# Fewer weight tiles split ahead of the second FFN tile's silu: six instead of eight

## The chip, the cores and the metric

The kernel runs on all 8 cores of one Trainium2 chip, one batch element of x on each. The cores share nothing but the chip's memory. The metric is the device time of the slowest core, in microseconds (us).

## The reference

```
x = L0_attn_x                                    # (8, 512, 512) float32
xn = layernorm(x)
q, k, v = rope(xn @ Wq.T), rope(xn @ Wk.T), xn @ Wv.T         # 16 heads of 128
y = softmax(causal(q @ k.T * scale)) @ v
attn = (y / 3.0) @ Wo.T
g = (xn @ gate_w.T) * gate_s                     # gate_w, up_w: (1408, 512), values -1, 0, 1
u = (xn @ up_w.T) * up_s
ffn = ((silu(g) * u) @ down_w.T) * down_s        # down_w: (512, 1408), values -1, 0, 1
return x + attn + ffn
```

## The kernel before

**Products in parts.** Every fp32 operand of TensorE is kept as a rounded high part and a remainder, the low part; a product is then two or three matmuls (`products`). A weight tile of 128x512 passes through three hands: SyncE loads it into one of 5 staging buffers (`w_stage`, unit u in buffer u % 5), ScalarE copies it rounded to its place (the high part), and VectorE or GpSimd subtracts this from the staged tile (the low part). The last step frees the staging buffer: the load of unit u waits for the low part of unit u-5. So each engine's order of splits is also an order of loads. This work is called splitting a weight tile below.

**Order of the work.** There are 97 units (weight tiles), numbered 0 to 96: those of q, k, v and o, then for each of the 11 FFN tiles j = 0 to 10 its gate, up and down tile (units 64 + 3j to 66 + 3j). The kernel has no scheduler: every engine runs an order written out by hand, and semaphores alone tie them. `split_points` decides during which step of attention a unit is split. The last 13 units, 84 to 96, have places that come free only when attention has ended, and form the point `TAIL`. Their low parts alternate: even units on GpSimd, odd units on VectorE.

**The FFN.** TensorE computes a tile j as gate (8 matmuls here, as the ternary weights have no low part), up (8), and down of the tile before it (8), which needs that tile's hidden values in SBUF. ScalarE applies silu to the gate bank as soon as it is full; VectorE multiplies it with the up bank (`gated`, L969); ScalarE copies the high part of the hidden values out (L716) and VectorE the low part (L938), for which `down` waits on TensorE:

```
def wait_hidden(j):
    wait_unit("down", j, 0)
    pe.wait_ge(hid_lo, j + 1)
```

The first FFN tile is done inside the last head of attention. For tiles 1 to 4 ScalarE and VectorE then run `gate` and `split_hidden` (or `gated` and `split_hidden`), the splits that `tail_units(j)` names, and two size measurements of low parts (`low_part_size`, L730 on ScalarE, L869 on VectorE). `tail_units(0)` stands ahead of tile 1. After tile 4 the sizes of all 33 FFN weights are in, VectorE reduces them to a flag, TensorE sums it (`count_low_parts`, L561), and a branch picks the matmuls of tiles 5 to 10 and their down products.

Banks: gate and up of even tiles are `p_q` and `p_k`, those of odd tiles `p_v` and `p_o`; `down` accumulates in the three `p_sc` banks and `p_y`.

Of the kernel before, what the change touches and what calls it, by code (L numbers as in the profile page):

```python
# [189 lines left out]
def share(items, part, parts):  # L190

    return items[part * len(items) // parts:(part + 1) * len(items) // parts]

TAIL_FIRST = 8


def tail_units(j):

    units = units_at(TAIL)
    if j < J_EARLY:
        return units[:TAIL_FIRST]
    return share(units[TAIL_FIRST:], j - J_EARLY, J_FIRST - 1 - J_EARLY)

# [948 lines left out]
```

## Time and profile before

| | |
|---|---|
| three runs | 338.73, 339.68 and 383.57 us, median 339.68 us |
| profiled execution, its own time | 337.89 us |
| span of its slowest cores (2 and 5) | 335.7 us |
| spans of its eight cores | 333.6 to 335.7 us |
| mean granted TensorE clock of the cores | 0.986 to 0.999 |

The times of the trace are microseconds from the start of a core's span, durations and starts of instructions. PE is TensorE, PEld its weight loads, DVE VectorE, ACT ScalarE, POOL GpSimd, SP SyncE. The profiled execution's own time is 2.2 us above the span of its slowest core.

### The profile page before, as it was taken

What the parts mean: (1) busy time and instruction counts of PE and PEld (TensorE: products, weight loads), DVE (VectorE), ACT (ScalarE), POOL (GpSimd) and SP (SyncE); (2) the same over time, 40 slices, a digit from 0 to 9 for tenths busy, and PEclk for the clock granted to TensorE, in tenths of its full rate; (3) what the DMA queues carried; (4) which work ended last, traced back from release to release, by engine and by line L of the source; (5) the groups of instructions that cost most, each with busy time, mean ns of one, the idle gap of its engine ahead of it and who ended that gap; (6) DMA issues with size and microseconds to landing.
All of it is one profiled execution on the core that took longest, in us unless ns stands there. A gap on an engine that the chain in (4) does not pass through costs nothing.

```text
span 335.7 us, 4824 instructions; the slowest of 8 cores (333.6 to 335.7 us)
## 1 busy us (share of the span) xinstructions
PE 324.5 (97%) x1617; PEld 275.2 (82%) x1617; DVE 217.0 (65%) x459; ACT 210.6 (63%) x457; POOL 171.6 (51%) x177
## 2 busy tenths in 40 slices
PE   6899999999999999999999999999999997999994
PEld 5688888888888888888888888888888876878883
DVE  3956767578666665758474646779899963651334
ACT  2358677779857565778474648698888765742220
POOL 1634655556975353586644545788977543110003
PEclk9599999999999999999999999999999999999998
DMA  7951320112741202036402020438647367000003
GB/s 183 284 134 34 96 64 0 63 64 62 158 103 54 64 2 62 31 96 131 121 0 62 4 62 19 138 112 173 136 126 191 108 165 189 0 0 0 2 0 129
DMA packets 15881, 28.72 MB, mean 86 GB/s; under 512 B 1904, under 2 KB 2032, under 8 KB 15856
## 3 DMA queue, kind: packets, MB, share of 16 engines
q1 hardware_dynamic: 15856, 28.40, 31.9%
q8 instruction: 15, 0.25, 0.4%
q14 instruction: 10, 0.08, 0.1%
HBM read 27.34 MB, written 1.05 MB: 85 GB/s over the span
## 4 chain that ended last, share of the span: by engine, by line
PE 79%; issue 11%; DMA 4%; DVE 2%; POOL 2%; ACT 1%; POOLq 0%; SPq 0%; DVEq 0%; ACTq 0%
PE p_q L216 14%; PE p_k L216 14%; PE p_v L216 13%; PE p_o L216 11%; PE p_sc L481 9%; PE p_y L511 9%; PE p_sc L493 5%; DMA w_stage<-in_w 2%; PE p_y L441 2%; DMA acc<-in_x 1%; PE p_y L216 1%; PE p_v L441 1%; POOL w_ring L798 1%; POOL acc L846 1%; DVE probs L901 1%
## 5 line engine op out<-in xcount | busy, mean ns | idle before, releaser
L798 POOL TENSOR_TENSOR w_ring<-w_stage,w_ring 128x512 fp32r<-128x512 f32 x60 | 77.0, 1303 | 56.9 <-ACT w_ring L662 56.9
L816 POOL TENSOR_TENSOR swap<-swap,sin 64x512 f32<-64x512 f32 x32 | 41.6, 1300 | 30.2 <-ACT swap L672 30.0
L662 ACT ACTIVATE w_ring<-w_stage 128x512 fp32r<-128x512 f32 x85 | 49.1, 629 | 11.7 <-DMA w_stage<-in_w 11.5
L216 PE MATMUL p_q<-xt,w_ring 128*128 128x512 f32 x216 | 52.5, 391 | 0.0
L216 PE MATMUL p_k<-xt,w_ring 128*128 128x512 f32 x216 | 52.1, 389 | 0.0
L682 ACT ACTIVATE probs<-probs,neg_max 128x512 f32<-128x512 f32 (+1 forms) x64 | 35.2, 553 | 26.1 <-DVE neg_max L917 26.1
L811 POOL TENSOR_SCALAR probs<-probs,inv_sum 128x512 f32<-128x512 f32 (+1 forms) x64 | 36.8, 593 | 28.2 <-DVE inv_sum L924 28.2
L917 DVE CUSTOM_DVE_ANT_0 probs<-p_sc,mask 128x512 f32<-128x512 f32 (+1 forms) x64 | 28.9, 489 | 30.3 <-PE p_sc L481 28.6
L216 PEld LDWEIGHTS p_k<-xt,w_ring 128*128 128x128 f32 x216 | 40.5, 188 | 8.4
L216 PEld LDWEIGHTS p_q<-xt,w_ring 128*128 128x128 f32 x216 | 39.5, 188 | 7.8 <-issue 0.2
L216 PE MATMUL p_v<-w_ring,xt 128*128 128x512 f32 x156 | 38.8, 397 | 0.0
L216 PE MATMUL p_o<-w_ring,y 128*128 128x512 f32 x156 | 38.1, 393 | 0.0
L511 PEld LDWEIGHTS p_y<-probs_t,v 128*128 128x128 f32 x192 | 30.6, 189 | 3.2
L481 PE MATMUL p_sc<-qk 128*128 128x512 f32 (+2 forms) x192 | 33.2, 322 | 0.0
L511 PE MATMUL p_y<-probs_t,v 128*128 128x512 f32 (+2 forms) x192 | 33.0, 321 | 0.0
L216 PEld LDWEIGHTS p_o<-w_ring,y 128*128 128x128 f32 x156 | 28.5, 188 | 5.5
L216 PEld LDWEIGHTS p_v<-w_ring,xt 128*128 128x128 f32 x156 | 28.4, 188 | 5.5
L481 PEld LDWEIGHTS p_sc<-qk 128*128 128x128 f32 x192 | 30.1, 189 | 2.9 <-DVE qk L938 0.3
L938 DVE TENSOR_TENSOR probs_t<-p_sc,probs_t 128x512 fp32r<-128x512 f32 (+1 forms) x48 | 27.0, 589 | 0.0
L853 DVE TENSOR_TENSOR w_ring<-w_stage,w_ring 128x512 fp32r<-128x512 f32 x25 | 22.9, 919 | 4.0 <-ACT w_ring L662 4.0
L690 ACT ACTIVATE probs_t<-p_sc 128x512 fp32r<-128x512 f32 (+1 forms) x48 | 23.5, 534 | 0.6 <-PE p_sc L493 0.2
L928 DVE TENSOR_TENSOR p_q<-p_q,cos 64x512 f32<-64x512 f32 x16 | 11.1, 691 | 19.2 <-ACT swap L672 19.1
(127 smaller groups left out, 472.8 us busy)
## 6 DMA issues: line engine op xcount, KB each, us to landing
w_stage<-in_w SPq DMA_DIRECT2D x97, 256.0 KB, 3.1
acc<-in_x SPq DMA_DIRECT2D x4, 256.0 KB, 5.5
out<-acc SPq DMA_DIRECT2D x4, 256.0 KB, 2.7
mask<-in_const SPq DMA_DIRECT2D x1, 256.0 KB, 4.4
down_s<-in_down_s SPq DMA_DIRECT2D x1, 256.0 KB, 4.3
cos<-in_const SPq DMA_DIRECT2D x1, 128.0 KB, 3.7
sin<-in_const SPq DMA_DIRECT2D x1, 128.0 KB, 4.2
ident<-in_const SPq DMA_DIRECT2D x1, 64.0 KB, 2.3
```

What stands on the lines that cost most here:

```text
L216: mm = pe.matmul(out, w(a), x(b), start=start and i == 0, stop=stop and i == len(passes) - 1)
L481: mm = pe.matmul(p_sc[bank][:, at:at + width], qk[:, 0, q_part, i * P:(i + 1) * P], qk[:, 1, k_part, 0:width], start=q_part == LO, stop=k_ ...
L511: mm = pe.matmul(p_y[:, j * P:], v[:, g % 2, v_part, j, h * DH:(h + 1) * DH], probs_t[:, p_part, cols], start=j == first and v_part == LO, ...
L662: nc.scalar.activation(w_part(u, HI), stage[:, u % STAGES], ACT.Copy).then_inc(w_hi, 1)
L682: nc.scalar.activation(probs[:, cols], probs[:, cols], ACT.Exp, bias=neg_max[:, r:r + 1], scale=-1.0, accum_out=row_sum[:, r:r + 1]).then_ ...
L690: nc.scalar.activation(probs_t[:, HI, cols], p_sc[bank][:, 0:width], ACT.Copy).then_inc(pt_hi, 1)
L798: nc.gpsimd.tensor_tensor(w_part(u, LO), stage[:, u % STAGES], w_part(u, HI).bitcast(F32), ALU.subtract).then_inc(w_lo["pool"], 1)
L811: nc.gpsimd.tensor_scalar(probs[:, cols], probs[:, cols], inv_sum[:, r:r + 1], 1.0, ALU.mult, ALU.mult).then_inc(prob_done, 1)
L816: nc.gpsimd.tensor_tensor(swap[0:2 * ROT, c], swap[0:2 * ROT, c], sin[:], ALU.mult).then_inc(qk_sin[c], 1)
L853: nc.vector.tensor_tensor(w_part(u, LO), stage[:, u % STAGES], w_part(u, HI).bitcast(F32), ALU.subtract).then_inc(w_lo["dve"], 1)
L917: nc.vector.tensor_tensor_reduce(out=probs[:, score_cols(i)], in0=p_sc[bank][:, at:at + width], in1=mask[:, T - width:], scale=-SCALE, sca ...
L938: nc.vector.tensor_tensor(to, bank, hi.bitcast(F32), ALU.subtract).then_inc(signal, 1)
```

## The change

The constant that cuts the list of the last 13 weight tiles goes from 8 to 6:

```
-TAIL_FIRST = 8
+TAIL_FIRST = 6
```

`tail_units` gives the rest out evenly over the FFN tiles 1 to 4: five units as 1, 1, 1, 2 before, seven units as 1, 2, 2, 2 now.

| split after | before | now |
|---|---|---|
| attention, ahead of tile 1 | 84 to 91 | 84 to 89 |
| tile 1 | 92 | 90 |
| tile 2 | 93 | 91, 92 |
| tile 3 | 94 | 93, 94 |
| tile 4 | 95, 96 | 95, 96 |

The order of the units, the engine of each low part, the loads, GpSimd's and SyncE's programs and TensorE's program stay as they are.

On ScalarE, ahead of tile 1: the last rows are the high parts of units 84 to 91 (places in probs_t, v and the ring); `swap<-p_v` is tile 1's silu and `y<-p_o` its hidden high part.

```order
 L662 ACTIVATE probs_t<-w_stage 128x512 x2
 L662 ACTIVATE v<-w_stage 128x512 x4
-L662 ACTIVATE w_ring<-w_stage 128x512 x2
 L705 ACTIVATE swap<-p_v,gu_s 128x512
 L716 ACTIVATE y<-p_o 128x512
```

The two copies of units 90 and 91 no longer stand between the copy of unit 89 and the silu of tile 1.

On ScalarE, after the hidden high parts of tiles 2 (`y<-p_k`) and 3 (`y<-p_o`):

```order
 L705 ACTIVATE swap<-p_q,gu_s 128x512
 L716 ACTIVATE y<-p_k 128x512
-L662 ACTIVATE w_ring<-w_stage 128x512
+L662 ACTIVATE w_ring<-w_stage 128x512 x2
 L730 ACTIVATE mask,lo_size<-v 128x512 x2
 L705 ACTIVATE swap<-p_v,gu_s 128x512
 L716 ACTIVATE y<-p_o 128x512
-L662 ACTIVATE w_ring<-w_stage 128x512
+L662 ACTIVATE w_ring<-w_stage 128x512 x2
 L730 ACTIVATE mask,lo_size<-w_ring 128x512 x2
 L705 ACTIVATE swap<-p_q,gu_s 128x512
```

Each of these two tiles now has two copies ahead of the next tile's silu, where it had one.

On VectorE, ahead of tile 1: the low parts of units 85 (probs_t), 87 and 89 (v) and 91 (the ring), then the product and the hidden low part of tile 1.

```order
 L853 TENSOR_TENSOR probs_t<-w_stage,probs_t 128x512
 L853 TENSOR_TENSOR v<-w_stage,v 128x512 x2
-L853 TENSOR_TENSOR w_ring<-w_stage,w_ring 128x512
 L969 SCALAR_TENSOR_TENSOR p_o<-p_o,gu_s,swap 128x512
 L938 TENSOR_TENSOR y<-p_o,y 128x512
```

The low part of unit 91 no longer stands ahead of tile 1's product; on this engine it comes after tile 2's hidden low part, and that of unit 93 moves from there to after tile 3's.

## Rows read from the trace of the kernel before

**Rows 1.** First part of the page, the slowest core, core 2.

```profile
PE 324.5 (97%) x1617; PEld 275.2 (82%) x1617; DVE 217.0 (65%) x459; ACT 210.6 (63%) x457; POOL 171.6 (51%) x177
```

**Rows 2.** Timeline, TensorE of core 2: start, duration, line, tile; [idle before, releaser].

```profile
276.64 1.98 PE L216 MATMUL p_q<-xt,v 128*128 128x512 f32 x8
278.46 1.97 PE L216 MATMUL p_k<-xt,v 128*128 128x512 f32 x8
282.49 2.37 PE L216 MATMUL p_sc<-w_ring,y 128*128 128x512 f32 x6 [2.06 <-DVE y L938]
...
287.81 1.98 PE L216 MATMUL p_o<-xt,w_ring 128*128 128x512 f32 x8
...
295.06 1.52 PE L216 MATMUL p_sc<-w_ring,y 128*128 128x512 f32 x6
...
298.69 1.98 PE L216 MATMUL p_o<-xt,w_ring 128*128 128x512 f32 x8
```

**Rows 3.** Timeline, ScalarE of core 2.

```profile
273.87 0.63 ACT L662 ACTIVATE v<-w_stage 128x512 fp32r<-128x512 f32 x1 [0.91 <-DMA w_stage<-in_w]
277.76 1.28 ACT L662 ACTIVATE w_ring<-w_stage 128x512 fp32r<-128x512 f32 x2 [3.26 <-DMA w_stage<-in_w]
278.95 0.67 ACT L705 ACTIVATE swap<-p_v,gu_s 128x512 f32<-128x512 f32 x1
...
283.47 0.67 ACT L705 ACTIVATE swap<-p_q,gu_s 128x512 f32<-128x512 f32 x1
```

**Rows 4.** Timeline, VectorE of core 2, then one row of GpSimd.

```profile
279.08 1.24 DVE L853 TENSOR_TENSOR w_ring<-w_stage,w_ring 128x512 fp32r<-128x512 f32 x1 [3.85 <-ACT w_ring L662]
280.24 0.75 DVE L969 SCALAR_TENSOR_TENSOR p_o<-p_o,gu_s,swap 128x512 f32<-128x512 f32 x1
281.65 0.69 DVE L938 TENSOR_TENSOR y<-p_o,y 128x512 fp32r<-128x512 f32 x1 [0.66 <-ACT y L716]
...
286.20 0.68 DVE L853 TENSOR_TENSOR w_ring<-w_stage,w_ring 128x512 fp32r<-128x512 f32 x1
...
278.47 1.30 POOL L798 TENSOR_TENSOR w_ring<-w_stage,w_ring 128x512 fp32r<-128x512 f32 x1 [4.09 <-ACT w_ring L662]
```

**Rows 5.** Busy time by stretch, core 2; the third number from the end is the granted clock.

```profile
280.00:285.50 5.50, 3.44 (x10) 2.39 (x10) 3.03 (x5) 3.56 (x9) 1.29 (x1) 0.78 0.28 95
```

**Rows 6.** Timeline, TensorE: the same wait on cores 1, 4 and 5, then core 5's next up.

```profile
281.91 1.63 PE L216 MATMUL p_sc<-w_ring,y 128*128 128x512 f32 x6 [0.68 <-DVE y L938]
...
283.23 1.61 PE L216 MATMUL p_sc<-w_ring,y 128*128 128x512 f32 x6 [1.61 <-DVE y L938]
...
283.44 1.61 PE L216 MATMUL p_sc<-w_ring,y 128*128 128x512 f32 x6 [1.75 <-DVE y L938]
...
287.16 1.98 PE L216 MATMUL p_o<-xt,w_ring 128*128 128x512 f32 x8
```

**Rows 7.** Spans of the cores, with their mean granted clock.

```profile
core 2: 335.7 us, clock 0.993
...
core 4: 335.6 us, clock 0.992
core 5: 335.7 us, clock 0.987
```

**Rows 8.** Timeline, core 2, from tile 3's full up bank to its hidden values.

```profile
289.89 0.76 DVE L969 SCALAR_TENSOR_TENSOR p_o<-p_o,gu_s,swap 128x512 f32<-128x512 f32 x1 [1.82 <-PE p_o L216]
...
291.32 0.69 DVE L938 TENSOR_TENSOR y<-p_o,y 128x512 fp32r<-128x512 f32 x1 [0.67 <-ACT y L716]
```

**Rows 9.** Loads of weight tiles issued from 262 to 300, core 2, to landing.

```profile
DMA to landing us min/median/max: 2.4/3.2/5.5
```

**Rows 10.** Timeline, core 2, the last size, tile 5's silu and the flag.

```profile
299.23 0.63 ACT L730 ACTIVATE mask<-w_ring 128x512 f32<-128x512 f32 x1 [0.86 <-POOL w_ring L798]
...
299.86 0.67 ACT L705 ACTIVATE swap<-p_v,gu_s 128x512 f32<-128x512 f32 x1
...
300.59 0.19 PE L561 MATMUL p_q<-ones,lo_any 128*1 128x1 f32 x2
```

## The prediction

> **What bounds the kernel now.** I read the page's busy times first: TensorE is busy for 324.5 of 335.7 us [rows 1], so nothing can pay that doesn't take idle time or slow matmuls from TensorE. Then its timeline from the end of attention on. It is unbroken but for one place: down of tile 1 starts at 282.49, 2.06 us after the up bank of tile 2 is full, released by VectorE's hidden low part [rows 2]. From there to the end it runs without a pause, so what is won at this place is won at the end of the span.
>
> Who is late there? Followed back by the rows: the hidden low part (L938) starts at 281.65, released by ScalarE's copy (L716), that one stands behind VectorE's product (L969, 280.24), behind both tile 1's silu (278.95 to 279.62) and VectorE's own low part of unit 91, which ends at 280.32 [rows 3, 4]. The silu had its bank full at 274.8 and stands behind the copies of units 90 and 91, which began at 277.76 after 3.26 us of waiting for their loads [rows 3]. ScalarE had finished unit 89 at 274.50. So the FFN chain waits for two weight tiles that TensorE first uses in tiles 8 and 9.
>
> After the pause the matmuls of core 2 are also slow: over 280.0 to 285.5 the granted clock is 0.78 [rows 5], a mix of the two levels 2.4 and 1.2 GHz; before the fall TensorE had been idle for the 2.06 us.
>
> **The cost of the pause, core by core.** By starts, since ends are modelled. Core 2: from the start of up (p_k) to the start of down (p_sc) 282.49 - 278.46 = 4.03 us, where eight matmuls at the full clock take 278.46 - 276.64 = 1.82; the pause costs 2.21. From down to the next up bank (p_o) 287.81 - 282.49 = 5.32, where the same stretch two tiles on takes 298.69 - 295.06 = 3.63; the clock costs 1.69. Together 3.90 us [rows 2]. Core 5: it idles 1.75, and down to up is 287.16 - 283.44 = 3.72, 0.09 over 3.63; on core 2 the bracketed idle is 0.15 less than the loss by starts, so core 5 loses 1.75 + 0.15 + 0.09 = 2.0. Core 4 loses 1.61 + 0.24 = 1.85, core 1 the least of all, 0.68 + 0.24 = 0.9 [rows 6]. The other four lie between cores 1 and 5 or level with 5. Only core 2 had the slower clock there.
>
> **What the change does to it.** Units 90 and 91 leave ScalarE's queue ahead of the silu, unit 91 leaves VectorE's ahead of the product. Call the start of tile 1's gate T; it is two banks of 1.82 before tile 2's gate at 276.64, so 273.0 on core 2 [rows 2], and the up bank is full near T + 3.7. ScalarE ends unit 89 at 274.50 = T + 1.5 and can start the silu when the gate bank is full, T + 1.9, done by T + 2.6: before the up bank. The product then starts with the full up bank, and the hidden low part is out 2.2 us after it, as tile 3 shows, where the up bank was full at about 289.8 and L938 ended at 292.01 [rows 8]. That is T + 5.9. TensorE asks for it at T + 7.3, when tile 2's gate and up are through. The pause goes wholly, with 1.4 us to spare; the slow clock behind it on core 2 should go too.
>
> **What is late next.** From the end of the hidden copy (281.65) to silu 2 (283.47) ScalarE took one weight copy and two sizes, 1.8 us; a pair of copies takes 1.2 (277.76 to 278.95), so one more copy costs 0.6 [rows 3, 4]. By tiles:
> - Tile 1: ScalarE ends its hidden copy at T + 5.1, copies unit 90 (landed by 277.76 = T + 4.8 [rows 3]), takes two sizes, and has silu 2 done at about T + 7.7. The up bank of tile 2 is full at T + 7.3: the product is 0.4 late, but down 2 comes only at T + 12.7, against T + 10. Cost 0.
> - Tile 2: one more copy on ScalarE (+0.6). Units 91 and 92 and the sizes end at about T + 11.6, silu 3 at T + 12.3, up bank 3 full at T + 12.7. Cost 0, with 0.4 us to spare, and 3.6 more until down 3 is due. VectorE has the low part of 91 and two sizes from T + 9.7 to T + 11.5. Cost 0, cover 1.2 us.
> - Tile 3: again +0.6 on ScalarE; silu 4 is done at T + 17.4, up bank 4 full at T + 18.1. Cost 0.
> - Tile 4 has the same work as before. This tile decides: silu 5 ends at 300.53 and the flag matmul starts at 300.59, while TensorE is through with up 5 at about 300.5 [rows 2, 10]. The chain from up bank 4 over two copies, GpSimd's low part of 96, its size and silu 5 is exactly as long as TensorE's own, so a delay there costs TensorE one for one. It is unchanged in length, and starts from the same event: cost 0.
> - Loads: the load of 95 waits for the low part of 90, on GpSimd now at about T + 7 instead of 279.77 = T + 6.8; the load of 96 for the low part of 91, at T + 10.5 instead of 280.32 = T + 7.3. With the longest landing of 5.5 us [rows 9] unit 96 is there by T + 16; ScalarE wants it at T + 20. Cost 0, cover 4 us. Loads 90 to 94 are issued as before.
>
> **A rule on a shared port.** The low part of unit 91 took 1.24 us beside GpSimd's low part of unit 90 (278.47 to 279.77), and 0.68 where GpSimd was still [rows 4]. The Trainium skill, page "SBUF — State Buffer", section "Who interferes with whom", says that a VectorE instruction with two SBUF inputs and a GpSimd instruction that reads SBUF exclude each other, the later one waiting out the earlier. By that rule the 0.68 begin at 279.77 and end at 280.45; the trace has 280.32 and so agrees within 0.13. By row and rule alike the meeting may return as 91 beside 92 in tile 2, where it lengthens VectorE's 1.8 us by 0.56 (row) or up to 1.3 (rule) against a cover of 1.2 and then 3.6: nothing either way.
>
> **The sum.** Each core's span less its loss: core 2 335.7 - 3.9 = 331.8, core 5 335.7 - 2.0 = 333.7, core 4 335.6 - 1.85 = 333.75 [rows 7], core 1 and the others end lower. The slowest core is then at 333.7: 2.0 us, 0.6%, less than 335.7. The profiled execution would take 337.89 - 2.0 = 335.9 us. The median of the runs, 339.68, lies 1.8 above the profiled one; carried over, 337.7 us. It lies between the bounds of the unknown part: 0.9 us (the core with the smallest pause is the slowest) and 3.9 us (the slowest cores have the slow clock, as core 2). I take 2.0, as two of the three slowest cores show it. A measurement here tells about 2% from no change, 6.8 us; the whole stake is less.
>
> **Rivals.**
> - The larger gain. In the timed runs the pause is often followed by the slow clock on the slowest core, and all of it goes: 3.9 us, 335.8. For it: core 2 was tied for slowest with it. Against: one core of eight had it. Chance 0.2.
> - The pause stays, or comes back a tile later: unit 89's load, with the loads of all cores running at once, or a copy pair in tile 2 puts the silu late. Gain 0 to 0.9, 338.8 to 339.7. For it: ScalarE waits 0.91 us for unit 89's load [rows 3] and landing varies by 3 us [rows 9]. Against: unit 89 may be 2.9 us later than it was before TensorE waits (1.5 to the up bank's product, 1.4 more to down). That the change does not take the two tiles off the chain at all belongs here. Chance 0.2.
> - Slower. The load of unit 96 is issued about 3.2 us later relative to T, and everything behind it (copy, low part, size 32, silu 5, flag) has no cover at all in tile 4. If it lands more than 9.5 us after its issue instead of at most 5.5, each further us costs one; over 11.5 it eats the 2.0 won, and at 13 the kernel is at about 341.2. For it: a load's issue-to-landing doubles when loads queue. Against: then no other load is queued on this core. Chance 0.04.
>
> The forecast itself, a gain of about 1.2 to 2.8 us: 0.56.
>
> **Range and chances.** The larger gain and my forecast reach from 335.8 to 338.5; the medians of this kernel scatter by about half of 338.73 to 339.68 besides. To leave out no more than 2 in 10 it takes in the core-1 bound, 338.8, with 1 us of scatter, and goes 0.6 below 335.8: 335.2 to 339.8. Faster by over 2% needs 6.8 us, more than any core loses: 0.02. Slower by over 2%: 0.03. Within 2%: 0.95.
>
> **What the profile after would show.** Right: on ScalarE silu 1 directly behind unit 89, starting with the full gate bank; down 1 on TensorE without idle before it on every core, and no granted clock under 1 near 280; up to down in 1.8 us; the flag matmul within 0.1 us of the end of up 5; the slowest span near 333.7. Wrong: idle before down 1, 2 or 3, or before the down of tile 4 and the flag, or a lower clock in some other stretch of the FFN.

## The result and the profile after

The changed kernel takes 336.08 us (median of four runs, 335.93 to 336.68), the kernel before 339.69 in the same comparison. The ratio is 0.990, 95% interval 0.9875 to 0.9926: 3.4 us less, by the interval 2.5 to 4.2. (The two medians lie 3.6 us apart.) Two later comparisons gave 0.9914 (0.9885 to 0.9944) and 0.9911 (0.9886 to 0.9937), 2.9 and 3.0 us. The profiled execution took 336.18 us against 337.89, only 1.7 us less. Comparisons here leave out disturbed runs, as that of 383.57 us.

The slowest core of the profile is now core 6. Its TensorE answers to [rows 2]; the columns are start, duration, line, tile:

```profile
275.76 1.98 PE L216 MATMUL p_o<-xt,w_ring 128*128 128x512 f32 x8
277.58 1.98 PE L216 MATMUL p_q<-xt,v 128*128 128x512 f32 x8
279.39 1.98 PE L216 MATMUL p_k<-xt,v 128*128 128x512 f32 x8
281.20 1.52 PE L216 MATMUL p_sc<-w_ring,y 128*128 128x512 f32 x6
282.56 0.62 PE L216 MATMUL p_y<-w_ring,y 128*128 128x512 f32 x2
283.02 1.98 PE L216 MATMUL p_v<-xt,v 128*128 128x512 f32 x8
284.83 1.98 PE L216 MATMUL p_o<-xt,w_ring 128*128 128x512 f32 x8
```

From up of tile 2 (p_k) to down of tile 1 (p_sc) are 1.81 us, from down to the next up (p_o) 3.63, and no row has a bracket with idle time. The other seven cores show no idle there either.

The next lines show the engines behind it on core 6 and answer to [rows 3, 4, 8]. They are ScalarE's silu of tile 1, VectorE's product, ScalarE's and VectorE's hidden parts, then unit 90's copy (L662) and GpSimd's low part of it:

```profile
275.97 0.69 ACT L705 ACTIVATE swap<-p_v,gu_s 128x512 f32<-128x512 f32 x1 [0.63 <-PE p_v L216]
277.58 1.98 PE L216 MATMUL p_q<-xt,v 128*128 128x512 f32 x8
277.86 0.76 DVE L969 SCALAR_TENSOR_TENSOR p_o<-p_o,gu_s,swap 128x512 f32<-128x512 f32 x1 [1.01 <-PE p_o L216]
278.65 0.60 ACT L716 ACTIVATE y<-p_o 128x512 fp32r<-128x512 f32 x1 [1.99 <-DVE p_o L969]
279.15 0.62 ACT L662 ACTIVATE w_ring<-w_stage 128x512 fp32r<-128x512 f32 x1
279.28 0.69 DVE L938 TENSOR_TENSOR y<-p_o,y 128x512 fp32r<-128x512 f32 x1 [0.67 <-ACT y L716]
...
279.85 1.30 POOL L798 TENSOR_TENSOR w_ring<-w_stage,w_ring 128x512 fp32r<-128x512 f32 x1 [3.54 <-ACT w_ring L662]
```

The silu now waits for TensorE's gate bank, not the other way round, and the product for the up bank. The hidden low part ends at 279.97, 1.2 us before TensorE starts down 1 at 281.20. The prediction had 1.4.

The flag after tile 4 answers to [rows 10], on the same core:

```profile
295.71 1.97 PE L216 MATMUL p_o<-xt,w_ring 128*128 128x512 f32 x8
296.25 0.63 ACT L730 ACTIVATE mask<-w_ring 128x512 f32<-128x512 f32 x1 [0.85 <-POOL w_ring L798]
...
296.88 0.67 ACT L705 ACTIVATE swap<-p_v,gu_s 128x512 f32<-128x512 f32 x1
...
297.62 0.19 PE L561 MATMUL p_q<-ones,lo_any 128*1 128x1 f32 x2
```

From the start of up of tile 5 to the flag matmul (L561) are 1.91 us, 1.90 before: the tight chain there has kept its length. The granted clock answers to [rows 5]:

```profile
core 6: us, PE busy (x) PEld busy (x) DVE busy (x) ACT busy (x) POOL busy (x), PEclk, DMA share, GB/s
280.00:288.00 8.00, 8.00 (x37) 6.61 (x36) 4.56 (x7) 5.52 (x14) 2.52 (x2) 1.00 0.34 113
```

And the spans, which answer to [rows 7]:

```profile
core 2: 333.7 us, clock 0.996
...
core 4: 332.4 us, clock 0.992
core 5: 333.4 us, clock 0.988
core 6: 334.0 us, clock 0.987
```

### The profile page after: what moved, and what is told of

Same layout as the page of the kernel before. It is cut to its first block, busy times and chain, and to the rows that moved or that the text cites. A ratio compares the mean times of both kernels' runs of the same rounds, so it can differ in the third digit from the quotient of the medians.

```text
span 334.0 us, 4824 instructions; the slowest of 8 cores (332.4 to 334.0 us)
## 1 busy us (share of the span) xinstructions
PE 324.4 (97%) x1617; PEld 274.7 (82%) x1617; DVE 218.6 (65%) x459; ACT 210.3 (63%) x457; POOL 171.8 (51%) x177
## 4 chain that ended last, share of the span: by engine, by line
PE 83%; issue 11%; DMA 2%; POOL 2%; ACT 1%; SPq 0%; POOLq 0%; DVE 0%; ACTq 0%; DVEq 0%
PE p_v L216 14%; PE p_q L216 14%; PE p_k L216 14%; PE p_o L216 12%; PE p_sc L481 9%; PE p_y L511 9%; PE p_sc L493 5%; DMA w_stage<-in_w 2%; PE p_y L441 1%; PE p_y L216 1%; PE p_v L441 1%; PE p_sc L216 1%; POOL w_ring L798 1%; POOL acc L846 1%; ACT w_ring L662 1%
## 5 line engine op out<-in xcount | busy, mean ns | idle before, releaser
L662 ACT ACTIVATE w_ring<-w_stage 128x512 fp32r<-128x512 f32 x85 | 48.9, 628 | 11.1 <-DMA w_stage<-in_w 11.0
L853 DVE TENSOR_TENSOR w_ring<-w_stage,w_ring 128x512 fp32r<-128x512 f32 x25 | 23.8, 956 | 0.8 <-ACT w_ring L662 0.8
```

The source lines that it names most:

```text
L662: nc.scalar.activation(w_part(u, HI), stage[:, u % STAGES], ACT.Copy).then_inc(w_hi, 1)
L853: nc.vector.tensor_tensor(w_part(u, LO), stage[:, u % STAGES], w_part(u, HI).bitcast(F32), ALU.subtract).then_inc(w_lo["dve"], 1)
```

## The experiments

Two theories were to be tested. Theory 1: the chain of tile 1 stood behind two weight tiles in two engines' orders, and with them a pause of 0.7 to 2.1 us goes. Theory 2, on the size: behind the longer pauses the TensorE clock falls on some core in many runs, and this goes too. The ratios are against the kernel before on the same chip. Ten ahead, four ahead and two in tile one ran on a chip where the kernel before had 343.2 us, all others on one where it had 338.13 and 339.44.

**The change again**, twice.

> The changed kernel once more, against the kernel before on the same chip. Theory 1 (the pause ahead of down 1 is all that went, 2.0 us on the slowest cores): ratio 0.993 to 0.995, 1.7 to 2.4 us. Theory 2 (in most runs before, a slowest core also had the slow clock behind the pause, so up to 3.9 us goes): ratio 0.988 to 0.991, 3 to 4 us.

> The changed kernel a third time, beside the next one on the same chip. Ratio to before 0.988 to 0.993; no idle ahead of down 1, and none over 0.1 us ahead of the flag matmul.

Measured: 0.9914 (0.9885 to 0.9944) and 0.9911 (0.9886 to 0.9937), 2.9 to 3.0 us, and no idle ahead of down 1 in either profile. Both ratios lie between the two bands, just above the upper edge of theory 2 (0.991), and the first interval reaches into the band of theory 1. The times alone don't decide; the granted clocks further down do.

**Only unit 91 leaves the front.**

```
-TAIL_FIRST = 8
+TAIL_FIRST = 7
```

> TAIL_FIRST = 7: only unit 91 leaves the front, unit 90 stays ahead of the silu. Theory 1 (the chain waits for both tiles): the silu still waits for load 90 but saves one copy, and VectorE has no low part ahead of the product; in the trace of before the product would start at 279.0 instead of 280.24 on core 2 and at 279.3 instead of 281.2 on core 5, so the pause shrinks by 1.2 to 1.8 us and the time by 1.2 to 2.5 us. Rival (only the wait for the load matters, the copies and the low part are hidden): pause and time as with 8, within 0.3 us.

Measured: 0.9941 (0.9916 to 0.9966), 2.0 us. In the profile five cores have no idle ahead of down 1, the others 0.19, 0.49 and 0.68 us. Its slowest core, core 7:

```profile
278.82 0.63 ACT L662 ACTIVATE w_ring<-w_stage 128x512 fp32r<-128x512 f32 x1 [2.98 <-DMA w_stage<-in_w]
279.36 0.67 ACT L705 ACTIVATE swap<-p_v,gu_s 128x512 f32<-128x512 f32 x1
...
280.06 0.76 DVE L969 SCALAR_TENSOR_TENSOR p_o<-p_o,gu_s,swap 128x512 f32<-128x512 f32 x1 [3.50 <-ACT swap L705]
...
282.32 0.94 PE L216 MATMUL p_sc<-w_ring,y 128*128 128x512 f32 x3 [0.49 <-DVE y L938]
```

(The view ends after three of the matmuls of down 1.) One tile and its load still stand ahead of the silu, and of the pause only a small part is left. So the copy and the low part of 91 count, not the wait for unit 90's load alone.

**One engine's order alone.** In the first, only ScalarE's: the silu goes ahead of the copies of 90 and 91.

```
-            split_units(tail_units(J_EARLY - 1))
+            split_units(tail_units(J_EARLY - 1)[:6])
             ...
                 gate(j)
+                if j == J_EARLY:
+                    split_units(tail_units(J_EARLY - 1)[6:])
                 split_hidden(j)
```

> Half of the change: on ScalarE the silu of tile 1 goes ahead of the copies of units 90 and 91, on VectorE the low part of 91 stays ahead of tile 1's product. Theory 1 (both orders hold the chain): the product still waits for the low part of 91, which ends at 280.3; pause and time stay as before within 0.3 us. Rival (the late silu alone makes the pause): the pause and 2 to 3.6 us go, as with six.

Measured: 0.9985 (0.9959 to 1.001), not told from none. All eight cores keep an idle of 0.60 to 1.79 us ahead of down 1. Core 2 of its profile, the slowest:

```profile
276.74 0.67 ACT L705 ACTIVATE swap<-p_v,gu_s 128x512 f32<-128x512 f32 x1
...
278.94 1.19 ACT L662 ACTIVATE w_ring<-w_stage 128x512 fp32r<-128x512 f32 x2 [1.53 <-DMA w_stage<-in_w]
...
280.16 1.32 DVE L855 TENSOR_TENSOR w_ring<-w_stage,w_ring 128x512 fp32r<-128x512 f32 x1 [2.61 <-ACT w_ring L662]
281.40 0.75 DVE L971 SCALAR_TENSOR_TENSOR p_o<-p_o,gu_s,swap 128x512 f32<-128x512 f32 x1
...
283.65 0.69 PE L216 MATMUL p_sc<-w_ring,y 128*128 128x512 f32 x2 [1.79 <-DVE y L940]
```

The silu is done at 277.4, four us before the product starts: that one stands behind VectorE's low part of unit 91, which waits for ScalarE's copy, which waits for the load. A silu on time alone gives nothing that can be told from none.

In the second, only VectorE's order: the low part of 91 goes behind tile 1's hidden low part.

```
-                for u in tail_units(j):
+                units = tail_units(j)
+                if j == J_EARLY - 1:
+                    units = units[:6]
+                elif j == J_EARLY:
+                    units = tail_units(J_EARLY - 1)[6:] + units
+                for u in units:
```

> The other half: ScalarE as before, with units 90 and 91 ahead of the silu; on VectorE the low part of 91 follows tile 1's hidden low part. Theory 1: the product can start when the silu ends, 279.6 instead of 280.24 on core 2, and nothing sooner on core 5; gain 0 to 0.6 us. Rival (VectorE's low part, lengthened beside GpSimd's, makes the pause): over 1.5 us.

Measured: 0.9978 (0.9952 to 1.0005), 0.7 us at the middle and not told from none. All eight cores keep an idle of 0.50 to 1.35 us ahead of down 1. The change clears both orders and brings more than either half, with intervals that don't meet: the chain passes through two queues that hold the same loads, and clearing one leaves the other. The halves don't add up to exactly the change, as in the first half the copies of 90 and 91 still stand ahead of tile 1's hidden copy on ScalarE; a run with both halves and no more was not made.

**A longer pause**, for theory 2.

```
-TAIL_FIRST = 8
+TAIL_FIRST = 10
```

> TAIL_FIRST = 10: units 90 to 93 ahead of tile 1's silu, two more than before. Theory 2 (the pause ahead of down 1 sets the time, and the longer it is the more cores have the slow clock behind it): two more copies on ScalarE, 1.2 us, and a possible wait for load 93 lengthen the pause to 3 to 4.5 us; the slow clock follows it on most cores instead of one, and the time is 2 to 4 us longer than before (ratio 1.005 to 1.012). Rival (the slow clock has nothing to do with the pause): longer by the pause alone, 1.2 to 1.8 us, with the slow clock on at most one core near 285.

Measured: 1.0114 (1.007 to 1.0158), 3.9 us slower. The time alone doesn't tell the theories apart, as the pause grew by more than the rival's 1.2 to 1.8 us on some cores. The clock does: the idle ahead of down 1 is 2.90 to 4.80 us, and the granted clock falls behind it on seven of the eight cores; core 2, then its stretch:

```profile
282.83 1.98 PE L216 MATMUL p_k<-xt,v 128*128 128x512 f32 x8
289.61 2.90 PE L216 MATMUL p_sc<-w_ring,y 128*128 128x512 f32 x6 [4.80 <-DVE y L938]
```

```profile
288.00:296.00 8.00, 6.39 (x20) 5.11 (x21) 4.03 (x7) 5.49 (x13) 1.29 (x1) 0.64 0.00 0
```

The profiles from this chip show low clock in attention too (core 2 has 0.84 over 88 to 96 us and 0.81 over 232 to 240), also in kernels without the pause, so its times are compared only with each other. No profile of the kernel before was taken on it. The fall near 288 stands behind the pause: the two kernels without a pause that ran beside it have 1.00 on every core from 280 to 296.

**Fewer still ahead**, and where the rest goes.

```
-TAIL_FIRST = 8
+TAIL_FIRST = 4
```

> TAIL_FIRST = 4: units 88 and 89 leave the front as well, and tile 4 gets three copies (units 94 to 96) where it had two. Theory (the pause of tile 1 is wholly gone at 6, and the chain of tile 4 up to the flag has no cover): nothing more is won at tile 1, and one copy more, 0.5 to 0.6 us, stands fully on TensorE's path ahead of the down of tile 4: 0.4 to 0.7 us slower than with 6, about 2.4 us faster than before, ratio 0.992 to 0.994. Rival (tile 4 has cover): the time of 6, within 0.2 us.

Measured: 0.9967 (0.9938 to 0.9996), only 1.1 us faster than before. No pause ahead of down 1, but every core idles 1.02 to 1.04 us ahead of the flag. Core 0 of its profile:

```profile
299.68 1.66 ACT L662 ACTIVATE w_ring<-w_stage 128x512 fp32r<-128x512 f32 x3
...
300.38 3.00 POOL L798 TENSOR_TENSOR w_ring<-w_stage,w_ring 128x512 fp32r<-128x512 f32 x2 [3.81 <-ACT w_ring L662]
...
303.40 0.63 ACT L730 ACTIVATE mask<-w_ring 128x512 f32<-128x512 f32 x1 [0.97 <-POOL w_ring L798]
...
304.76 0.19 PE L561 MATMUL p_q<-ones,lo_any 128*1 128x1 f32 x2 [1.04 <-ACT swap L705]
```

Expected were 0.4 to 0.7 us for one more copy. The price is higher because units 94 and 96 both have their low part on GpSimd: two in a row take 3.00 us, where the one in tile 4 of the changed kernel takes 1.35, and the last size waits for the second. It falls 1.8 us behind the next kernel; what the idle doesn't explain of that is within the intervals.

Beside it ran the change with its two tiles in another place, as 3, 1, 1, 2.

```
-    return share(units[TAIL_FIRST:], j - J_EARLY, J_FIRST - 1 - J_EARLY)
+    later = units[TAIL_FIRST + 2:]
+    return units[TAIL_FIRST:TAIL_FIRST + 2] * (j == J_EARLY) + share(later, j - J_EARLY, J_FIRST - 1 - J_EARLY)
```

> Six ahead as in the change, but units 90, 91 and 92 all follow in tile 1, then 93, 94, and 95 with 96: before's spread but for the two tiles, which come just behind tile 1's silu and hidden values. Theory (leaving the front is all that counts, where in tiles 1 to 3 they land is covered): ScalarE's silu 2 comes 1.2 us later than with 6 and down 2 still has 1.5 us of cover; the time of 6 within 0.3 us, ratio 0.989 to 0.993. Rival (the spread matters): a pause ahead of down 2, part of the gain lost.

Measured: 0.9916 (0.9884 to 0.9948), the ratio of the change itself, and no idle ahead of any down of tiles 1 to 4 in its profile. The last one took four ahead with the nine others as 3, 2, 2, 2, so that tile 4 has its two copies again.

```
-    return share(units[TAIL_FIRST:], j - J_EARLY, J_FIRST - 1 - J_EARLY)
+    at = {1: (4, 7), 2: (7, 9), 3: (9, 11), 4: (11, 13)}[j]
+    return units[at[0]:at[1]]
```

> Four ahead, but the nine units that follow spread as 3, 2, 2, 2 instead of 2, 2, 2, 3, so that tile 4 has its two copies again. Theory (the copy in tile 4 was all that four ahead lost, 1.0 us of idle ahead of the flag): the idle ahead of the flag is under 0.1 us again and the time that of six within 0.4 us. Rival (later splits cost elsewhere, by later loads or by VectorE): slower than six by 0.6 us or more.

Measured: 0.9912 (0.9885 to 0.9939), 335.94 us beside 336.0 of the change on the same chip. On the slowest core up 5 (295.59) to flag (297.49) is 1.90 us again. What four ahead lost was tile 4's third copy and GpSimd's second low part there, which these runs don't tell apart, and nothing else that shows. No version measured beats the change.

**The kernel before, looked at twice more.**

> The kernel before once more, for its profile alone. Theory 2: every core shows 0.7 to 2.1 us of idle ahead of down 1; on one or more cores with idle near 2 us the granted clock is under 1 in the 8 us from 280, and such a core is the slowest. Rival: no core shows it again, and the 3.4 us of the comparison came from elsewhere.

> As the look before: how many cores have the slow clock behind the pause, and whether these are the slowest.

Measured: 338.84 and 339.78 us. The idle ahead of down 1 and the granted clock of the 8 us from 280, by core, put together from the timelines and stretches of three profiles of this kernel:

```
profile      core: idle us (s: the clock fell behind it)
before       0: 1.20   1: 0.68   2: 2.06 s 3: 1.70  4: 1.61  5: 1.75  6: 1.20  7: 1.78
first look   0: 1.92 s 1: 2.05   2: 1.78   3: 0.86  4: 1.78  5: 1.16  6: 1.73  7: 1.83 s
second look  0: 2.52 s 1: 2.52 s 2: 1.02   3: 1.29  4: 1.25  5: 0.86  6: 1.56  7: 1.84 s
```

In the first look core 7 is the slowest at 336.8 us, in the second core 1 at 337.6; each has the fall. Two cores of the first look, with pauses 0.2 us apart, show its price. Core 7, then its stretch:

```profile
279.30 1.98 PE L216 MATMUL p_k<-xt,v 128*128 128x512 f32 x8
283.10 2.22 PE L216 MATMUL p_sc<-w_ring,y 128*128 128x512 f32 x6 [1.83 <-DVE y L938]
285.12 1.05 PE L216 MATMUL p_y<-w_ring,y 128*128 128x512 f32 x2
285.97 2.63 PE L216 MATMUL p_v<-xt,v 128*128 128x512 f32 x8
288.44 1.77 PE L216 MATMUL p_o<-xt,w_ring 128*128 128x512 f32 x7
```

```profile
280.00:288.00 8.00, 6.17 (x21) 4.62 (x20) 5.43 (x8) 5.57 (x14) 1.67 (x2) 0.79 0.36 88
```

Core 1 of the same execution, and its stretch:

```profile
283.39 1.63 PE L216 MATMUL p_sc<-w_ring,y 128*128 128x512 f32 x6 [2.05 <-DVE y L938]
...
287.14 1.98 PE L216 MATMUL p_o<-xt,w_ring 128*128 128x512 f32 x8
```

```profile
280.00:288.00 8.00, 5.95 (x26) 4.62 (x26) 5.41 (x8) 5.63 (x13) 1.96 (x2) 1.00 0.25 88
```

Down to up takes 5.34 us on core 7 and 3.75 on core 1: the fall costs 1.6 us, as on core 2 of [rows 2], where 5.32 stands against 3.71 to 3.75 on the seven other cores. The other four cores marked s take 5.15 to 5.35.

**How often.** A core may also have a stretch of low clock in the first 24 us, in all these kernels; over that stretch core 7 of the first look has 0.86, core 2 of the profile before 1.00. A core with both falls comes to a mean clock of 0.982 (that core 7), one with only the fall near 280 to 0.992 to 0.995 (the five other marked cores), one with only the early stretch, at 0.86, to 0.986 to 0.990. So a mean of 0.984 or less points to both. On the chip of most runs the kernel before has 31 timed runs that count, each with the span and mean clock of every core. In 13 of them such a core exists, and it is the slowest of its run each time; these runs have a median of 339.4 us, the other 18 one of 337.7. None of the 12 runs of the change there has a core under 0.986; their median is 335.9. So the change is worth 1.8 us against the runs without such a core and 3.5 against those with one. The count is a lower bound for the fall, as a core that has it alone doesn't show in the mean (core 1 of the second look, 0.995, was the slowest at 337.6 us), and the 1.8 us may hold some of it for the same reason.

The half edits go the same way. Silu first has such a core in 3 of 12 runs and product first in 2 of 12, with smaller pauses in their profiles than the kernel before; seven ahead in none of 8 and four spread in none of 6. That the low stretch in the timed runs is the one near 280 rests on the profiles; for the single runs it is likely, not shown.

## Why the prediction held, and where it was off

- **The pause and who causes it: right.** It is gone on all eight cores, and the half edits show both engines' orders as its cause, as the chain in the rows said.
- **What is late next: nothing, right.** On core 6 silu 1 starts with the full gate bank, the hidden values are out 1.2 us early (1.4 foretold), no down waits. Other places of the two tiles give the same time.
- **Tile 4 as the place without cover: right**, and shown by four ahead, where one tile more brought 1.02 to 1.04 us of idle. Here my price for such a copy, 0.6 us, was too small, since it left out GpSimd's second low part.
- **The sum: the mis-sized term is what I carried from the profile to the runs.** I took 2.0 us, core 5's loss, and gave the fall of the clock to the rival with 0.2. The measured gain is 3.4 (2.9 and 3.0 in the repeats), outside the 1.2 to 2.8 that I called the forecast. The time, 336.08, lies 0.3 us from the rival's 335.8 and 1.6 from my 337.7; the range held because it took that rival in. Against the profiled execution the sum holds: 1.7 us less there, 334.0 for the slowest span where 333.7 was foretold. What I misjudged are the 1.8 us between the profiled execution and the median, which I carried over as if the change would leave them. After the change the two lie 0.1 us apart.

Two things stood in the 1.8 us. One is the fall. In the profile one core had it, core 2, and it only tied for slowest. It had come to tile 1 early: up of tile 2 starts at 278.46 there and at 279.72 on core 5. By up of tile 3 it was 0.65 us behind core 5 [rows 2, 6], and at the end level with it.

```profile
279.72 1.97 PE L216 MATMUL p_k<-xt,v 128*128 128x512 f32 x8
```

The five marked cores of the two looks have spans of 336.3 to 337.6 us, four of them with the early stretch at 1.00, so the fall near 280 is what makes them long. The early stretch costs little: in the 16 timed runs of the change, cores with a mean clock of 0.985 to 0.989 have a median span of 333.4 us, those from 0.995 up 333.0. The other thing is the draw of few runs: 339.68 was the higher of only two runs that count, while the 31 of the later comparisons have a median of 338.2, 2.3 us above the 335.9 of the change there. How the 1.8 us divide between the two stays open, and with it whether the usual gain is nearer to 2.3 or to 3.4 us.

- **The rule on the shared port** cost nothing, as expected. In tile 2, the place foretold, VectorE's low part of 91 ran first on core 6 and took its usual 0.68 us, GpSimd's of 92 took 1.37. The meeting is seen again in the changed kernel's front, where on core 6 VectorE's low part of unit 89 took 1.48 us beside GpSimd's of unit 88. The Trainium skill, page "SBUF — State Buffer", section "Who interferes with whom", has the later one wait out the earlier; the trace agrees:

```profile
274.74 1.56 POOL L798 TENSOR_TENSOR v<-w_stage,v 128x512 fp32r<-128x512 f32 x1
...
275.37 1.48 DVE L853 TENSOR_TENSOR v<-w_stage,v 128x512 fp32r<-128x512 f32 x1 [0.22 <-ACT v L662]
```

GpSimd ends at 276.30, VectorE 0.55 later, where alone it takes 0.68.

## What to carry to other kernels

Work that is needed late and waits for a load must not stand in an in-order queue ahead of work that is needed now; look for it in every queue that the chain passes, since clearing one of two gave nothing here that could be told from none. Cost a TensorE pause with the slow stretch that may follow it, and ask in how many cores and runs it does: with the slowest of eight cores as the metric, a fall on one core is the time. Where one profiled execution is faster than the median of the runs, look at more profiles and more runs before you carry the difference over: here part of it was a cost that the change removed, and part the draw of two runs.

## What the runs showed of the hardware

TensorE's granted clock fell to a mix with 1.2 GHz after idles of 1.83, 1.84, 1.92, 2.06 and twice 2.52 us in this place, and not after one of 2.05, nor after any of the 17 shorter ones up to 1.78; a fall cost 1.4 to 1.6 us against cores that had the pause alone. With idles of 2.9 to 4.8 us it fell on seven of eight cores. I had not expected such short pauses to bring it about in so many runs. The same program took 338 to 339 us on one chip, with mean granted clocks of 0.981 to 1.000, and 343 on another, with 0.963 to 0.997.
